# Two mixtures folded into one weight product that is formed beside the first stage; x by channel for the convolution

## What was changed

The two mixtures are linear in x apart from the gates. The program now forms, once, the products of the first mixture's base weight W2 and output weights B2 with the second mixture's base, rank and router weights (Wf, Af, Rf): W2 and B2 are transposed on TensorE, five groups of float32 products make the rows of a composite block `CC` (640 rows of 512 + 128 + 8 columns), and the block is written to memory and loaded again for the last stage. Weights for this are loaded first of the large inputs. Three groups run before the first convolution and two between its quarters.

In the last stage all four router products of a chunk share one matmul, the second mixture's base and ranks are taken from x and from the first mixture's gated ranks, and the sparsemax threshold is a maximum over (sum - 1)/count.

In the first stage the tables are made in quarters of 8 positions, the small coefficients move from GpSimd to VectorE and the mask to GpSimd, there are eight Hankel buffers instead of four, and ScalarE copies x into `xh`, where the 256 values of one position lie side by side. The diff, cut:

```diff
+CW = DIM + P + NE
+CL = DIM + P
+CROWS = KC + 1
+ON_CHIP_BLOCKS = [("Wc", KC * DIM), ("CC", CROWS * CW), ("A2", KC * P), ("Bf", DIM), ("R2", KC * NE)]
+ON_CHIP_AT, _n = {}, 0
+for _name, _w in ON_CHIP_BLOCKS:
+    ON_CHIP_AT[_name] = _n
+    _n += _w
...
+        turn_in, comp_in, turned_w, turned_out = (sem(ctx, n) for n in ("turn_in", "comp_in", "turned_w", "turned_out"))
...
+                sp.dma_start(comp_right[:, :, a:b], t["l1_w"][:, L1_AT[block]:L1_AT[block] + KC * (b - a)]
+                             .rearrange("p (c n) -> p c n", c=KC)).then_inc(comp_in, 16)
             sp.dma_start(skip[:], t["skip"]).then_inc(params_in, 16)
             sp.dma_start(lensi[:], t["lengths"]).then_inc(params_in, 16)
             sp.dma_start(kernel_rows[:, DIM:RROW], t["zeros"]).then_inc(rows_stored, 16)
...
+            load_quarter(0)
+            for q in range(1, QUARTERS):
+                store_rows(q)
+                load_quarter(q)
+            sp.wait_ge(factors_ready, QUARTERS)
...
+            sp.wait_ge(comp_copied, 2 * CROWS)
+            sp.dma_start(t["l1_comp"][:, 0:KC * CW], kept_f[:, TURN_AT:TURN_AT + KC * CW]).then_inc(comp_stored, 16)
+            sp.dma_start(t["l1_comp"][:, KC * CW:], comp_stage(KC)).then_inc(comp_stored, 16)
+            sp.wait_ge(comp_stored, 32)
...
+            kernels(0)
+            for q in range(1, QUARTERS):
+                tables(q)
+                if q == 1:
+                    dve.wait_ge(mask_ready, KC)
+                else:
+                    mask_turn(q - 2, 2)
+                    mask_turn(q - 2, 3)
+                right_factor(q)
+                left_factor(q)
+                mask_turn(q - 1, 0)
+                kernels(q)
+                mask_turn(q - 1, 1)
+            mask_turn(QUARTERS - 2, 2)
+            mask_turn(QUARTERS - 2, 3)
 
...
         @block.scalar
         def _(act):
+            def turned_weights(k):
+                act.wait_ge(turned_w, k + 1)
+                bank = psum[:, TURN_BANKS[k], :]
+                if k < KC:
+                    act.activation(comp_left[:, k, 0:DIM], bank, ACT.Copy).then_inc(turned_out, 1)
+                else:
+                    act.activation(comp_left[:, :, DIM:], bank.rearrange("p (c n) -> p c n", c=KC), ACT.Copy).then_inc(turned_out, 1)
+
+            for k in range(KC + 1):
+                turned_weights(k)
...
+            def by_channel(q):
+
+                if q == 0:
+                    act.wait_ge(x_in, 16 * KC)
+                at = slice(q * NB, (q + 1) * NB)
+                act.activation(xh[:, at, :].rearrange("p s (c b) -> p s c b", c=KC), u_all[:, :, :, at].rearrange("p c b s -> p s c b"),
+                               ACT.Copy).then_inc(xh_ready, 1)
+
+            def composite_wide(i):
+                act.wait_ge(comp_done, i + 1)
+                act.activation(comp_stage(i)[:, 0:DIM], comp_banks(i)[0], ACT.Copy).then_inc(comp_copied, 1)
+
+            def composite_narrow(i):
+                act.activation(comp_stage(i)[:, DIM:], comp_banks(i)[1], ACT.Copy).then_inc(comp_copied, 1)
+
             sines(0)
+            by_channel(0)
+            for i in range(3):
+                composite_wide(i)
+            for i in range(3):
+                composite_narrow(i)
             sines(1)
+            for q in range(1, QUARTERS):
+                by_channel(q)
+            sines(2)
+            composite_wide(3)
+            sines(3)
+            composite_wide(4)
+            composite_narrow(3)
+            composite_narrow(4)
             hw.high(act, 0, "H0", range(7), fresh=True)
         @block.gpsimd
         def _(pool):
             then, tt, ts, _ = chained(pool, pool_step)
 
+            spare = sk[:, 17, 0:SEQ]
+
...
-            def convolve(it):
-                for k in range(NCB):
-                    pe.wait_ge(bank_free, it * NCB + (k + 1))
-                    for s in range(PB):
-                        h = k * PB + s
-                        pe.wait_ge(hankel_in[h % NB], it * (16 * PB * NCB // NB) + 16 * (h // NB + 1))
-
-                        for d in range(KC):
-                            n = KC - d
-                            u = resid[:].rearrange("p c (b s) -> p c b s", s=SEQ)[:, 0:n, :, bass.ds(it * (PB * NCB) + h, 1)]
-                            a = (s * KC + d) * BATCH
-                            mm = pe.matmul(psum[:, k, a:a + n * BATCH], hankel[:, h % NB, (KC - 1 - d) * P:(KC - d) * P],
-                                           u.rearrange("p c b s -> p c (b s)"), start=(d == 0), stop=(d == KC - 1))
-                        if s < PB - 1:
-                            mm.then_inc(hankel_free, 1)
-                    mm.then_inc(conv_done, 1)
-
+            def convolve(q, k):
+                pe.wait_ge(bank_free, q * NCB + (k + 1))
+                for s in range(PB):
+                    h = k * PB + s
+                    pe.wait_ge(xh_ready, q + 1)
+                    pe.wait_ge(hankel_in[h], 16 * (q + 1))
+
+                    for d in range(KC):
+                        a = (s * KC + d) * BATCH
+                        mm = pe.matmul(psum[:, k, a:a + (KC - d) * BATCH], hankel[:, h, (KC - 1 - d) * P:(KC - d) * P],
+                                       xh[:, q * NB + h, 0:(KC - d) * BATCH], start=(d == 0), stop=(d == KC - 1))
+                    if s < PB - 1:
+                        mm.then_inc(hankel_free, 1)
+                mm.then_inc(conv_done, 1)
+
+            def composite(i):
+
+                wide_part, narrow_part = comp_banks(i)
+                for c in range(KC):
+                    left_cols = comp_left[:, c, i * P:(i + 1) * P]
+                    pe.matmul(wide_part, left_cols, comp_right[:, c, 0:DIM], start=(c == 0), stop=(c == KC - 1))
+                    mm = pe.matmul(narrow_part, left_cols, comp_right[:, c, DIM:], start=(c == 0), stop=(c == KC - 1))
+                mm.then_inc(comp_done, 1)
+
+            def turn_weights():
+                pe.wait_ge(const_in, 16)
+                pe.wait_ge(turn_in, 32)
+                for k in range(KC + 1):
+                    for c in range(KC):
+                        at = TURN_AT + (c * DIM + k * P if k < KC else KC * DIM + c * P)
+                        tr = pe.transpose(psum[:, TURN_BANKS[k], c * P:(c + 1) * P], kept_f[:, at:at + P], const("ident"))
+                    tr.then_inc(turned_w, 1)
+
+            turn_weights()
+            pe.wait_ge(comp_in, 48)
+            pe.wait_ge(turned_out, CROWS)
+            composite(0)
+            composite(1)
             kernels(0)
-            pe.wait_ge(x_in, 16 * KC)
-            convolve(0)
-            kernels(1)
-            with pe.Fori(1, SEQ // (PB * NCB) - 1) as it:
-                convolve(it)
+            composite(2)
+            pe.wait_ge(comp_copied, 6)
+            for q in range(QUARTERS):
+                convolve(q, 0)
+                convolve(q, 1)
+                if q < QUARTERS - 1:
+                    kernels(q + 1)
+                convolve(q, 2)
+                if q < QUARTERS - 1:
+                    convolve(q, 3)
+                if q < 2:
+                    composite(3 + q)
 
             pe.wait_ge(sums_ready, 1)
             pe.matmul(psum[:, 4, 0:3], const("ones"), ffn[:, 4:7], start=True, stop=True).then_inc(sums_done, 1)
             pe.matmul(psum[:, 4, 4:16], const("ones"), l1[:, 32:44], start=True, stop=True).then_inc(sums_done, 1)
-            convolve(SEQ // (PB * NCB) - 1)
+            convolve(QUARTERS - 1, NCB - 1)
 
 
 PROD = {"P1": 0, "P6": 1, "P5": 2, "P2": 3, "P7": 4, "P4": 5, "P3": 6}
...
-                    sp.dma_start(raw[:, a:b], t["l1_w"][:, a:b]).then_inc(raw_in, 16)
-                sp.wait_ge(raw_in, 16 * len(L1_PIECES))
+                loads = (("Wc", t["l1_w"], L1_AT["Wc"], KC * DIM), ("CC", t["l1_comp"], 0, CROWS * CW),
+                         ("A2", t["l1_w"], L1_AT["A2"], KC * P), ("Bf", t["l1_w"], L1_AT["Bf"], DIM + KC * NE))
+                for block, src, at, width in loads:
+                    to = ON_CHIP_AT[block]
+                    sp.dma_start(raw[:, to:to + width], src[:, at:at + width]).then_inc(raw_in, 16)
+                sp.wait_ge(raw_in, 16 * len(loads))
...
-                    then(dve.scalar_tensor_tensor(out=tau, in0=ts_, scalar=-1.0, in1=kz, op0=ALU.add, op1=ALU.mult))
+
+                    tau = gat[:, 3, 0:SUBS]
+                    then(dve.scalar_tensor_tensor(out=alt, in0=cum, scalar=-1.0, in1=row(const("per_count")),
+                                                  op0=ALU.add, op1=ALU.mult))
+                    then(dve.tensor_reduce(tau, alt, AX_X, ALU.max))
...
+                    def base_products(first, last):
+                        for c, m in [(n // KC, n % KC) for n in range(first, last)]:
+                            mm = mm3(pe, psum[:, 4 + m, :], cc(c, m * P), xs(c), c == 0, False)
+                            if m == KC - 1:
+                                mm.then_inc(x_used, 1)
+
```

(187 more changed lines are left out.)

156 lines of the change are left out of this document (64 added, 92 removed).

## What the kernel has to compute

```python
x = x + attention(s4d_convolution(x))             # layer 0
x = x + octonion_ffn(labeled_linear(x))           # layer 0
x = x + binary_attention(adapters(x))             # layer 1
x = x + moe(moe_top2(x))                          # layer 1, below

# s4d_convolution, u: (B, H=32, L=512): kernel K by 64 complex modes, then a causal convolution
dtA = A * exp(log_dt)[:, None]
Ct = Cc * (jnp.exp(dtA) - 1.0) / A
K = 2.0 * jnp.einsum('hn,hnl->hl', Ct, jnp.exp(dtA[:, :, None] * jnp.arange(length))).real
y = (causal_conv(u, K) + u * D[:, None]) * mask[:, None, :]

# moe_top2 (x -> c): 8 experts of rank 16, the two best by softmax, the language's logit raised by 5
base = jnp.einsum('btd,od->bto', x, W)
gates = top2_softmax(jnp.einsum('btd,ed->bte', x, Wr) + bias)
h = jnp.einsum('btd,erd->bter', x, A)
c = base + 2.0 * jnp.einsum('bter,bte,eor->bto', h, gates, B)

# moe (c -> out): the same shape, gates by sparsemax
weights = sparsemax(jnp.einsum('bsd,ed->bse', c, W_router) + b_router)
h = jnp.einsum('bsd,edr->bser', c, lora_A)
out = jnp.einsum('bsd,od->bso', c, W_base) + b_base + jnp.einsum('bser,bse,ero->bso', h, weights, lora_B)
```

## Baseline

| | |
|---|---|
| time, median of 3 runs | 2289.22 us (2287.01 to 2290.56) |
| time of the profiled execution | 2286.44 us |
| its span in the profile | 2284.6 us |
| TensorE matmuls busy (PE) | 2184.6 us, 96% |
| weight loads (PEld) | 1873.9 us, 82% |
| VectorE (DVE) | 1293.8 us, 57% |
| GpSimd (POOL) | 1157.0 us, 51% |
| ScalarE (ACT) | 706.1 us, 31% |
| moved by DMA | 107.36 MB, mean 47 GB/s |

### Its profile

One profiled execution on the slowest core, in us unless ns is written; L12 is line 12 of the kernel. 1 busy time (PEld: TensorE's weight loads), 2 busy tenths in 40 slices (PEclk: granted clock), 3 DMA queues, 4 the chain that ended last, 5 costly groups with the idle time before them and its releaser, 6 DMA issues. The chain is left out here.

```text
span 2284.6 us, 36507 instructions
## 1 busy us (share of the span) xinstructions
PE 2184.6 (96%) x12100; PEld 1873.9 (82%) x12100; DVE 1293.8 (57%) x2340; ACT 706.1 (31%) x1458; POOL 1157.0 (51%) x1207
## 2 busy tenths in 40 slices
PE   2979999999999997999999999999989999989999
PEld 2668989889889896988989889898767788878887
DVE  6366565655656557565665756657556333354344
ACT  1032332323323233232332323323238322243222
POOL 5066775767757675775766757667500000042210
PEclk9999999999999999999999999999999999999999
DMA  4411111111112112111111121111124000001100
GB/s 144 126 56 37 47 37 37 49 52 46 37 37 60 41 47 74 38 38 55 56 37 37 37 64 46 37 37 38 57 77 141 29 0 0 0 19 37 37 18 18
DMA packets 90128, 107.36 MB, mean 47 GB/s; under 512 B 5024, under 2 KB 70720, under 8 KB 88912
## 3 DMA queue, kind: packets, MB, share of 16 engines
q1 hardware_dynamic: 88784, 102.35, 14.9%
q0 software_dynamic: 1280, 4.20, 0.6%
HBM read 102.27 MB, written 4.28 MB: 47 GB/s over the span
## 5 line engine op out<-in xcount | busy, mean ns | idle before, releaser
L159 PE MATMUL psum<-yc,wh 128*128 128x512 f32 x896 | 360.6, 402 | 25.3 <-DVE yc L1001 13.4
L160 PE MATMUL psum<-yc,wh 128*128 128x512 f32 x896 | 351.4, 392 | 0.0
L161 PE MATMUL psum<-yc,wh 128*128 128x512 f32 x896 | 351.2, 392 | 0.0
L1066 DVE TENSOR_TENSOR resid<-psum,resid 128x512 f32<-128x512 f32 x256 | 176.9, 691 | 157.5 <-PE psum L161 153.0
L159 PE MATMUL psum<-kept,yc 128*128 128x256 f32 x896 | 255.9, 286 | 1.7 <-DVE v_tok L1016 1.0
L687 POOL TENSOR_TENSOR wh<-wh_f,wh 128x256 fp32r<-128x256 f32 x256 | 191.6, 759 | 124.7 <-ACT wh L653 122.9
L161 PE MATMUL psum<-kept,yc 128*128 128x256 f32 x896 | 253.5, 283 | 0.0
L160 PE MATMUL psum<-kept,yc 128*128 128x256 f32 x896 | 253.5, 283 | 0.0
L159 PEld LDWEIGHTS psum<-yc,wh 128*128 128x128 f32 x896 | 169.8, 190 | 60.2 <-DVE yc L1001 14.9
L1763 POOL TENSOR_TENSOR x_lo<-resid,x_hi 128x512 fp32r<-128x512 f32 x16 | 21.7, 1388 | 383.9 <-ACT x_hi L1795 383.9
L159 PE MATMUL psum<-o_hi,wo 128*128 128x512 f32 x512 | 200.3, 391 | 2.9 <-issue 2.9
(11 more groups left out here) (264 smaller groups left out, 4819.0 us busy)
## 6 DMA issues: line engine op xcount, KB each, us to landing
raw<-in_attn_w SPq DMA_DIRECT2D x96, 512.0 KB, 4.9
wo_f<-in_attn_w SPq DMA_DIRECT2D x32, 512.0 KB, 4.0
hankel<-kernel_rows SPq DMA_DIRECT2D x32, 256.0 KB, 3.1
work_f<-in_oct_w SPq DMA_DIRECT2D x8, 680.0 KB, 4.0
resid<-in_xT SPq DMA_DIRECT2D x4, 1024.0 KB, 8.5
kept_f<-in_l_w SPq DMA_DIRECT2D x4, 1024.0 KB, 10.6
outT<-wide SPq DMA_DIRECT2D x16, 256.0 KB, 2.6
work_f<-in_oct_w SPq DMA_DIRECT2D x8, 384.0 KB, 3.2
```

Source lines behind the costliest of these rows:

```text
L159: pe.matmul(out, w[0], x[0], start=start, stop=False)
L160: pe.matmul(out, w[0], x[1], start=False, stop=False)
L161: return pe.matmul(out, w[1], x[0], start=False, stop=stop)
L1066: dve.tensor_tensor(part, psum[:, 5 + (GH + m) % 3, :], part, ALU.add).then_inc(tail_free, 1)
```

## On the chip

The edit saved 3.3% of the run time.

The changed kernel takes 2212.32 us (median of 4 runs, 2211.67 to 2216.21) against 2289.81 us before: 77.5 us less, a ratio of 0.9667 with a 95% interval of 0.9651 to 0.9684. The forecast was 2217 us, 2202 to 2233. The profiled execution took 2212.89 us.

The account below looks back on a forecast made before the run. TensorE, busy for 96% of the span, was taken as the bound, so fewer matmuls or waits there count. The sum was 2289 - 47 (last stage) - 25 (convolution) = 2217 us, range 2202 to 2233.

Parts of the forecast that it names:

- The last stage, forecast 47 us: Second layer's mixtures: 107 wide matmuls instead of 160, 12.0 us a tile less, 0.3 us given back, 47 us over four tiles.
- the step from one start to the next (0.227 us): Mixtures on TensorE: twelve wide matmuls take 2192.88 to 2195.60, priced at 0.227 us each.
- The rival, that the serial split between the two mixtures was the cost: Last stage: it gains by losing the serial step between mixtures, up to 49 us less, 2241 us; no chance given.
- The gate chain stays covered: Mixtures: sparsemax drops six steps of about 0.22 us, from 4.4 to 3.1 us, under 15 matmuls of 3.4 us.
- The convolution, forecast some 25 us earlier: First stage: with faster positions and an earlier start, less composites and waits, it ends some 25 us earlier.
- the 32 positions in 36 us instead of 72: Convolution: at the pace of contiguous f32 a position takes 1.1 us instead of 2.25, 36 us in all.
- the start 6 us earlier: Convolution: starts some 6 us earlier, with tables by quarters but 2.6 MB of weights loaded ahead of x.
- 9 us for the two composites between quarters: Convolution stage on TensorE: two composites give back 9 us of the gain.
- 10 us for waits: Convolution stage: waits between quarters, on VectorE's tables, ScalarE's copies and the stored rows, give back 10 us.

## Review

### Why the prediction was right

**The main cause.** Two places give the gain, 77.5 us in the medians and 73.8 us in the traces. In the last stage TensorE has 53 fewer wide matmuls in each of four tiles, and no wait between the mixtures takes their place: the stage fell from 273.2 to 224.2 us, by 49.0, and with the new first stage and the old mixtures it took 273.2 us again. In the first stage the convolution reads x side by side instead of 32 elements apart, and a position falls from 2.25 to 1.25 us: attention starts 25.7 us earlier, and with the stride alone put back, 25.2 us of these are lost and the kernel takes 2238.58 us instead of 2212.32.

**The last stage, forecast 47 us, measured 49.0.** The forecast priced a matmul by the step from one start to the next (0.227 us), not by its busy time (0.39 us), which would have given 83 us. The mixtures of the tile read closely fell by 11.5 us, which is 46 for four, a little under the forecast. The rest was not in the forecast: in the first tile TensorE no longer waits 2.8 us for VectorE's scaled copies. One of these took 4.74 us instead of 0.49 before, while GpSimd formed the low parts of the weights; with fewer blocks of weights left to GpSimd the longest took 1.72 us. That GpSimd held VectorE up is read from ends that fall together; no run separates the two. The rival, that the serial split between the two mixtures was the cost, fell: with that split taken out of the kernel before and all matmuls left, it took 2289.42 us against 2290.6.

**The gate chain stays covered: right, with no slack.** The forecast gave the shorter chain from router logits to gates 3.1 us under 3.4 us of matmuls. It took 3.35 us, since the forecast had left out its first step, under 3.59 us of matmuls; the gates were ready 0.06 us before TensorE used them. More steps of 0.2 us each would be on the path.

**The convolution, forecast some 25 us earlier, measured 26.8 us at its end and 25.7 us at the start of attention, on terms that missed and cancelled.** The forecast had the 32 positions in 36 us instead of 72 and the start 6 us earlier, and gave back 9 us for the two composites between quarters and 10 us for waits. These terms add up to 23 us, not 25. The pace was nearly right: 30 positions at full clock took 36.8 us, 1.23 us each, forecast 1.1. The start came 12.0 us earlier (43.2 to 31.2). The waits inside the stage were 4.9 us: 0.42 between quarters, and 4.47 near the end, for weights of a later stage that are issued behind the matrices and took 8.9 us to land beside the store of the composites (7.1 us, and a wait of 2.88, without that store). So the start gave 6 us more than forecast and the waits cost 5 us less, and the pace (3 us), the two positions behind the long wait at a granted clock of 0.50 (2 us) and small products that were left out (2.6 us) took most of that back. That the sum came so near is luck in its terms.

The two composites between quarters are 8.8 us of TensorE's time, as forecast, but they did not cost that: with all composites removed, attention started only 1.5 us earlier, because TensorE then waited 3.5 us for matrices and factors and took 3 us longer over the first four positions. The composites fill gaps that TensorE would otherwise wait through, and the forecast had counted both the work and the gaps as losses.

**The stride was the cause, not an assumption that happened to fit.** At two elements apart four positions take 5.16 us, at four elements 9.47, at 32 elements 9.3. The Trainium skill, "Advanced Engine Details and Errata", section "SBUF Cachelines", says that the on-chip memory has lines of 16 bytes and that at least two accesses to a line are needed to cover its access time. The step between 8 and 16 bytes that these runs show agrees with that. The eight buffers were not needed for most of it: the kernel before, given only x by channel, took 2265.24 us against 2290.6, 25.4 us less, with a single wait of over 2 us for a matrix inside the stage. Quarters, eight buffers and moved coefficients bring little beyond the copy: with all of them, and without the composites, the convolution starts 11.4 us earlier than with the copy alone (31.9 against 43.3 us), but attention only 3.4 us earlier (93.84 against 97.26).

### What to carry to other kernels

Price work removed from a saturated TensorE by the step between starts in the timeline, and ask of every operand that it streams how far apart neighbouring values lie: two float32 elements cost 3% here, four 1.9 times the time. A copy that packs the operand on an idle engine (15 us of ScalarE here) pays for itself when TensorE reads it more slowly than it could. Work that can be done once, like a product of weights, can go into TensorE's gaps in a stage that waits on others: 22 us of products delayed the next stage by 1.5 us here and saved 46 us later.

### What the runs showed of the hardware

- TensorE read float32 values 4 elements apart as slowly as 32 apart (9.47 and 9.32 us for four positions) and 2 apart almost as fast as side by side (5.16 and 5.00 us). Of the distances measured, the time rises once, between 2 and 4 elements.
- The same four positions took 7.96 us where TensorE had been idle for 5.91 us before them, and 5.00 us where composites had kept it busy. The row of the granted clock shows 1.00 in both. In the slow case it also shows 1.00 for the first 24 us of the program, in which TensorE had not run at all, so it does not tell the reason, which stays open. In the gap near the end the row does show one: 0.50 from 82 to 88 us, and two positions took 4.42 instead of 2.5 us.
- One VectorE copy of 128x512 took 4.74 us where the others took about 0.49, while GpSimd subtracted blocks of 128x2048 (4.6 to 4.7 us each); the same stands in all four traces with the old mixtures (4.74 us each), and TensorE waited 2.8 us behind it each time.
